# Last attention with both slopes on ScalarE for 15 of 25 tiles, a ring of three halves for the gathered rows, and one-hots shared between ScalarE and VectorE

## What was changed

In the counts stage every fourth group's low one-hots are made by VectorE (two comparisons with the row numbers), the rest by ScalarE as before. In the heads stage the gathered rows lie in a ring of three halves and the wide one-hots in three buffers (the third in rows of H); GpSimd takes its indices straight from SRC and waits only for the message that read a place 12 groups earlier; the loops are unrolled with constant addresses, and the order of the steps on VectorE, TensorE and ScalarE is another. In the head stage, for tiles 10 to 24 of each block, ScalarE adds the terms of both slopes, and VectorE takes the larger of the two in three instructions of 640 columns instead of 15 of 128.

```diff
-        rings = {"c2": 0, "g1": NG // 8}
+        rings = {"c2": 0}
...
                 for s in range(8):
                     n = at(ng, l, it * 8 + s)
-                    if name == "g1":
-                        gate(pool, "pool", sem(name + "_msg_done"), n + 1)
                     gate(pool, "pool", sem("idx_ready"), n + rings[name] * 8 + 1)
                     for c in range(2):
                         pool.indirect_dma_start(G[:, s, c, 0:width], None, table[:, :],
...
-        OHS = [OH, W0B[:, :, :].rearrange("p k f -> p (k f)").rearrange("p (k f) -> p k f", k=8)]
+        OHS = [OH, W0B[:, :, :].rearrange("p k f -> p (k f)").rearrange("p (k f) -> p k f", k=8),
+               H[:, 0:4, :].rearrange("p t f -> p (t f)").rearrange("p (k f) -> p k f", k=8)]
...
+        G3 = [ARENA[:, k:k + 8 * W260].rearrange("p (u c f) -> p u c f", u=4, c=2) for k in (0, 8 * W260, 7488)]
+
+        def heads_pool(pool):
+            for k in range(NG):
+                since(pool, "g1_msg_done", k - 11)
+                for c in range(2):
+                    pool.indirect_dma_start(G3[(k // 4) % 3][:, k % 4, c, :], None, tab260[:, :],
+                                            bass.IndirectOffsetOnAxis(ap=SRC[:, 2 * k + c:2 * k + c + 1], axis=0))\
+                        .then_inc(sem(f"g1_rows{k % 12}"), 16)
+
...
-            def body(half, v, more=True, further=True):
...
-                nc.vector.sem_inc(sem(name + "_z_ready"), 1)
...
+            def messages(half):
+                dve.wait_ge(sem("g1_exp_done"), half * 2 + 2)
-                if more:
-                    neighbours(half + 1)
...
-                    if u == 2 and more:
-                        segments(ch, half + 1)
...
-                nc.vector.tensor_scalar(SLOT[:, 4 * v:4 * v + 4, :].rearrange("p s c -> p (s c)"),
-                                        SRC[:, ds(half * 8 + 16, 8)], 0, None, ALU.add)\
-                    .then_inc(sem("idx_ready"), 4)
-
...
-                add_up(0)
-                add_up(1)
-                if more:
-                    shifts(ch, half + 1, 1 - v)
-                    assert ch.n == K, ch.n
-                add_up(2)
-                add_up(3)
-                if more and further:
-                    onehots(half + 2, v)
...
+            onehots(0)
+            onehots(1)
             neighbours(0)
-            segments(first, 0)
-            shifts(first, 0, 0)
-            assert first.n == KS, first.n
-            with dve.Fori(0, (HALVES - 2) // 4) as it:
-                for q in range(4):
-                    body(it * 4 + q, q % 2)
-            body(HALVES - 2, 0, further=False)
-            body(HALVES - 1, 1, more=False)
-            dve.wait_ge(sem(name + "_cur_stored"), NG + 2)
-
-        def gat_pe(pe, name, heads, d):
+            segments(0)
+            shifts(0)
+            neighbours(1)
+            for half in range(HALVES):
+                if half + 1 < HALVES:
+                    segments(half + 1)
+                exponents(half)
+                messages(half)
+                if half + 1 < HALVES:
+                    shifts(half + 1)
+                if half + 2 < HALVES:
+                    onehots(half + 2)
+                for u in range(4):
+                    add_up(half, u)
+                if half + 2 < HALVES:
+                    neighbours(half + 2)
+            dve.wait_ge(sem("g1_cur_stored"), NG + 2)
...
-            def body(half, v, ring):
-                relatives(half + 1, 1 - v)
-                score_rows(half + 1, 1 - v, ring + v)
-                transposes(half + 1)
-                sums(half, v, (0, 1))
-                ends(half + 1)
-                select(half + 1, 1 - v)
-                sums(half, v, (2, 3))
-                lookups(half + 1, 1 - v)
...
+            for half in range(HALVES):
+                if half + 1 < HALVES:
+                    ends(half + 1)
+                    select(half + 1)
+                sums(half, (0, 1))
+                if half + 1 < HALVES:
+                    lookups(half + 1)
+                sums(half, (2, 3))
+                if half + 2 < HALVES:
+                    relatives(half + 2)
+                    score_rows(half + 2)
+                    transposes(half + 2)
...
-            def body(half, v):
-                narrow(half + 1, 1 - v)
-                relatives(half + 1)
-                weights(half)
-                masks(half + 1)
-                widen(half + 1)
-                ends(half + 1)
-                destinations(half + 1, 1 - v)
-                store(half, v)
...
+            for half in range(HALVES):
+                if half + 1 < HALVES:
+                    ends(half + 1)
+                weights(half)
+                if half + 1 < HALVES:
+                    destinations(half + 1)
+                store(half)
+                if half + 2 < HALVES:
+                    narrow(half + 2)
+                    relatives(half + 2)
+                    masks(half + 2)
+                    widen(half + 2)
+            act.wait_ge(sem("g1_self_in"), 1)
...
                 if g in FIRST:
                     pairs_here(act, FIRST.index(g))
-                since(act, "rows_marked", 2 * g)
+                if g % 4 == 3:
+                    continue
+                since(act, "rows_marked", 2 * (g - g // 4))
                 for c in range(2):
                     last = nc.scalar.activation(APART[:, c, :], IOTA16[:, 0:P], ACT.Abs, bias=PAIR[:, g, c, 0:1])
                 last.then_inc(sem("rows_marked"), 1)
-                act.wait_ge(sem("rows_marked"), 2 * g + 1)
+                act.wait_ge(sem("rows_marked"), 2 * (g - g // 4) + 1)
...
                 for c in range(2):
                     last = nc.vector.tensor_scalar(KOH[:, g % 4, c, :], IOTA16[:, 0:AK], PAIR[:, g, c, 1:2], None,
                                                    ALU.is_equal)
+                    if g % 4 == 3:
+                        last = nc.vector.tensor_scalar(LOW[:, g % 4, c, :], IOTA16[:, 0:P], PAIR[:, g, c, 0:1], 0.0,
+                                                       ALU.add, ALU.is_equal)
...
+        OTHER = [flat_tt[:, 0:FIVE * P].rearrange("p (s d) -> p s d", s=FIVE),
+                 W0B[:, :, :].rearrange("p k f -> p (k f)")[:, 0:FIVE * P].rearrange("p (s d) -> p s d", s=FIVE),
+                 W1S[:, 0:3, :].rearrange("p k f -> p (k f)")[:, 0:FIVE * P].rearrange("p (s d) -> p s d", s=FIVE)]
...
                 for k in range(5):
                     for t in range(k * FIVE, (k + 1) * FIVE):
+                        if k >= 2:
+                            nc.scalar.activation(OTHER[k - 2][:, t % FIVE, :], psE[:, b % 2, 0:P], ACT.Identity,
+                                                 bias=es[:, t:t + 1])
                         last = nc.scalar.activation(WGT[:, b % 3, t, :], psE[:, b % 2, P:2 * P], ACT.Identity,
                                                     bias=es_low[:, t:t + 1])
                     last.then_inc(sem("low_ready"), 1)
...
             def larger(b):
                 for k in range(5):
                     dve.wait_ge(sem("low_ready"), 5 * b + k + 1)
+                    if k >= 2:
+                        part = WGT[:, b % 3, k * FIVE:(k + 1) * FIVE, :]
+                        nc.vector.tensor_tensor(part, part, OTHER[k - 2], ALU.max).then_inc(sem("larger_ready"), 1)
+                        continue
                     for t in range(k * FIVE, (k + 1) * FIVE):
                         tile = WGT[:, b % 3, t, :]
                         last = nc.vector.scalar_tensor_tensor(tile, FULL[b % 2], es[:, t:t + 1], tile, ALU.add, ALU.max)
```

More of the change, by code:

```diff
@@ L520, in segments, with shifts @@
                 nc.vector.tensor_tensor(V["row"][:, 0, :], V["row"][:, 0, :], V["row"][:, 1, :], ALU.mult)\
[L521 to L526, removed]
+                    .then_inc(sem("g1_ends_ready"), 1)
+            def shifts(half):
+                v = half % 2
+                same = SAME[:, half * 4:half * 4 + 4]
+                dve.wait_ge(sem("g1_selected"), half + 1)
                 sel = psE[:, 1, 0:2 * rows_n].rearrange("p (k a h) -> p k a h", k=8, a=2)
@@ L536, in shifts @@
                 ch.step(last)
-                dve.wait_ge(sem(name + "_ed_copied"), half * 4 + 4)
+                dve.wait_ge(sem("g1_ed_copied"), half * 4 + 4)
                 new = lk[:, 1 + 4 * v:5 + 4 * v, :].rearrange("p u h -> p h u")
@@ L541, in shifts @@
                 nc.vector.scalar_tensor_tensor(new[:, H1:H2, :], tmp, 0.2, tmp, ALU.mult, ALU.max)\
-                    .then_inc(sem(name + "_lk_ready"), 1)
-                dve.wait_ge(sem(name + "_lk_ready"), half + 1)
+                    .then_inc(sem("g1_lk_ready"), 1)
+                dve.wait_ge(sem("g1_lk_ready"), half + 1)
                 ch.step(nc.vector.tensor_tensor(V["sc_in"], old, lk[:, 1 + 4 * v:5 + 4 * v, H1:H2], ALU.subtract))
@@ L548, in shifts, with exponents @@
```

(122 more changed lines are left out.)

96 lines of the change are left out of this document (42 added, 54 removed).

## The computation

```python
def _gat(x, src, dst, W, a_src, a_dst, b, heads, ch, concat):
    n = x.shape[0]
    h = (x @ W).reshape(n, heads, ch)
    es = (h * a_src).sum(-1)
    ed = (h * a_dst).sum(-1)
    e = jax.nn.leaky_relu(es[src] + ed[dst], SLOPE)      # SLOPE = 0.2
    m = jax.ops.segment_max(e, dst, num_segments=n)
    w = jnp.exp(e - m[dst])
    den = jax.ops.segment_sum(w, dst, num_segments=n)
    alpha = w / den[dst]
    msg = h[src] * alpha[:, :, None]
    out = jax.ops.segment_sum(msg, dst, num_segments=n)
    out = out.reshape(n, heads * ch) if concat else out.mean(axis=1)
    return out + b
...
h = _gat(x, src, dst, W1, a1_src, a1_dst, b1, HEADS, HID, True)
h = jax.nn.relu(_layernorm(h, ln_g, ln_b))
out = _gat(h, src, dst, W2, a2_src, a2_dst, b2, 1, D_OUT, False)
```

## The kernel as it stood

| | us |
|---|---|
| time, median of 3 (5117.63 to 5122.12) | 5120.23 |
| the profiled execution's own time | 5123.83 |
| its span | 5122.1 |

### Profiler output for the unedited kernel

The page is one execution under the profiler, slowest core; times in us unless marked ns, Lnnn a source line. Parts: engine busy times, 40 slices in busy tenths (PEclk is TensorE's granted clock), DMA queues, the critical chain, the costliest instruction groups (busy, mean ns, idle before and its releaser), DMA issues.

```text
span 5122.1 us, 75429 instructions
## 1 busy us (share of the span) xinstructions
PE 3978.7 (78%) x20336; PEld 3192.3 (62%) x20336; DVE 2812.5 (55%) x9086; ACT 1873.6 (37%) x3957; POOL 1383.3 (27%) x1527
## 2 busy tenths in 40 slices
PE   3666599899487887989989898957777877736676
PEld 1111187788476675888879696946666666525565
DVE  5888722212577775223131414155666666679997
ACT  2999822222100001333334343312333333315554
POOL 2435530000277772000000000004444444311322
PEclk7555599999778776999999998977666666667888
DMA  5333334312233333121313031312222222301111
GB/s 123 84 84 88 85 98 132 110 62 84 60 104 105 105 104 51 65 84 62 103 45 114 34 115 35 110 39 73 63 66 67 65 66 65 48 26 39 39 45 38
DMA packets 225280, 382.11 MB, mean 75 GB/s; under 512 B 64880, under 2 KB 169041, under 8 KB 224843
## 3 DMA queue, kind: packets, MB, share of 16 engines
q1 hardware_dynamic: 153992, 246.75, 14.8%
q0 software_dynamic: 60192, 125.34, 10.8%
q10 hardware_dynamic: 10784, 6.46, 0.6%
HBM read 304.49 MB, written 73.90 MB: 74 GB/s over the span
## 4 chain that ended last, share of the span: by engine, by line
PE 48%; DVE 13%; issue 13%; DMA 5%; POOL 4%; SPq 3%; DVEq 2%; ACT 1%; POOLq 0%; ACTq 0%
PE psO L1101 14%; PE psO L1358 6%; PE psO L1096 6%; POOL ARENA L171 4%; DMA ARENA<-source_rows,SLOT 3%; PE psE L1060 3%; PE psO L228 3%; PE psO L672 2%; SPq L975 2%; PE psO L1105 2%; DMA adjacency_blocks<-ARENA 2%; PE psE L1071 1%; PE psL L1065 1%; PE psX L1065 1%; SPq L976 1%
## 5 line engine op out<-in xcount | busy, mean ns | idle before, releaser
L171 POOL DMA_INDIRECT ARENA<-source_rows,SLOT x928 | 907.7, 978 | 1292.0 <-issue 881.9
L1101 PE MATMUL psO<-ACCR,AFR 128*128 128x256 f32 x3125 | 764.7, 287 | 0.0
L1142 DVE SCALAR_TENSOR_TENSOR H<-psO,st,H 128x256 f32<-128x256 f32 x175 | 84.7, 484 | 1006.6 <-PE psO L1105 788.8
L1101 PEld LDWEIGHTS psO<-ACCR,AFR 128*128 128x128 f32 x3125 | 587.4, 188 | 4.8 <-issue 1.7
L1096 PE MATMUL psO<-ACC,ARENA 128*128 128x257 f32 (+1 forms) x2500 | 546.9, 381 | 20.1 <-ACT ARENA L1006 20.1
L1010 ACT CAST AFR<-ARENA 128x3200 fp32r<-128x3200 uint16 x125 | 358.1, 2869 | 538.1 <-PE psO L1105 538.1
L1096 PEld LDWEIGHTS psO<-ACC,ARENA 128*128 128x128 f32 x2500 | 474.8, 190 | 91.2 <-ACT ARENA L1006 25.9
L228 PE MATMUL psO<-ARENA,OHW 128*128 128x256 f32 x928 | 353.8, 518 | 164.7 <-DVE ATT L202 163.7
L1101 PE MATMUL psO<-RECR,AFR 128*128 128x256 f32 x1750 | 417.6, 281 | 0.0
L292 POOL COPY OH<-X 128x256 f32 (+1 forms) x25 | 10.2, 412 | 1476.8 <-DVEq L1909 1446.5
L228 PEld LDWEIGHTS psO<-ARENA,OHW 128*128 128x128 f32 x928 | 214.4, 255 | 209.9 <-DVE ATT L202 107.7
(11 more groups left out here) (435 smaller groups left out, 7648.1 us busy)
## 6 DMA issues: line engine op xcount, KB each, us to landing
ARENA<-adjacency_blocks SPq DMA_DIRECT2D x150, 800.0 KB, 4.3
adjacency_slots<-ARENA SPq DMA_DIRECT2D x405, 100.0 KB, 1.8
ARENA<-adjacency_slots SPq DMA_DIRECT2D x200, 100.0 KB, 2.0
adjacency_blocks<-ARENA SPq DMA_DIRECT2D x25, 800.0 KB, 3.5
WL<-adjacency_blocks SPq DMA_DIRECT2D x19, 800.0 KB, 4.3
ARENA<-source_rows,SLOT POOLq DMA_INDIRECT x928, 2.8
REC<-adjacency_blocks SPq DMA_DIRECT2D x6, 800.0 KB, 4.3
ACC<-edge_pairs POOLq DMA_DIRECT2D x257, 2.0 KB, 1.9
```

Of the source, the lines that this page charges most:

```text
L171: pool.indirect_dma_start(G[:, s, c, 0:width], None, table[:, :], bass.IndirectOffsetOnAxis(ap=SLOT[:, s, c:c + 1], axis=0))\
L1101: nc.tensor.matmul(psO[:, n % 2, 0:F], AFR[:, n % 2, s, :], rows, start=(s == 0 and part == 0), stop=False)
```

## Expected

VectorE was taken to bound the head stage, ScalarE the counts stage (then VectorE), a loop across engines the heads stage. Effects add: 5120 - 39 - 12 - 15 = 5054 us, range 4965 to 5130.

## On the chip

The kernel now needs 0.74% less time.

The changed kernel takes 5079.93 us (median of 5, 5074.39 to 5095.17) against 5120.23 us (5117.63 to 5123.17): ratio 0.9926, 95% interval 0.9916 to 0.9937. That is a gain of 0.7%, small but clear of the spread of either kernel. The profiled execution took 5077.58 us.

The account below looks back on a forecast made before the run.

Parts of the forecast that it names:

- The head stage, forecast -39 us: Head stage: VectorE bounds it; 15 adds go and 3 joins come, 1.6 us a block over 25 blocks, taken as -39 us.
- The counts stage, forecast -12 us: Counts stage: ScalarE's limit of 1.27 us a group gives way to VectorE's 1.23; 0.03 us over 404 groups, -12 us.
- The stage with four heads, forecast -15 us: Heads stage: two waits removed nearly cancel about 3 us of newly exposed ScalarE work; 0.25 us over 58 halves, -15 us.
- The prediction's way to the other side: Heads stage: low TensorE clock and exposed chain make a half 18 us; 75 us lost against 51 won, 5145 us; slower 0.15.

## Afterwards

### Why the prediction was right in its sum and wrong in two of its terms

The prediction was 5054 us (4965 to 5130), faster with a chance of 0.77; the kernel took 5080 us. Its sum was 66 us of gain, and 46.4 us lie between the two profiles. That the sum came near is luck: two of its three terms missed, by 51 and 75 us, in opposite directions.

**The main cause of the outcome.** The counts stage gives 63 us and the last attention 40 us; the stage with four heads takes 60 us back. With that stage as before and the other two changed the kernel took 5015.02 us, against 5079.93 with all of the change. The loss lies in the new order of the steps, not in the ring of gathered rows: with the ring, the buffers and the unrolled program of the change, but the steps in their old order, the kernel took 4873.47 us. The order alone costs 206 us. And with the new order, but the preparation of the next round moved from behind the last store of a round to ahead of it, it took 4859.53 us. (A round, called a half here, is 4 groups of 256 edges; the stage has 58 of them.)

**The head stage, forecast -39 us, measured -40.** The step was: VectorE is the limit, 15 adds of 0.266 us go and 3 joins of 0.80 us come. A block fell from 19.4 to 17.69 us. The joins start 0.74 us apart rather than 0.80, and ScalarE's 15 more adds stayed hidden, as forecast.

**The counts stage, forecast -12 us, measured -63.** The step that failed: VectorE's busy share, 1.13 us a group, was taken as a floor, with the new comparisons on top, so 1.23 us. (From 1.27 to 1.23 is 0.04 us a group and 16 us in all; the prediction wrote 0.03 and 12.) The engine was waiting between its instructions then, and a record that is followed by a wait is counted in full. Back to back, the next instruction starts 0.08 us before the record of the last one ends, and an ordinary group takes 1.01 us. One such overlap a group makes 0.08 of the 0.12 us between 1.13 and 1.01; what makes the rest is open. One with the two new comparisons takes 1.34 us, so the mean is (3 x 1.01 + 1.34)/4 = 1.09 us; measured 1.11. With VectorE making the low one-hots of every second group, not every fourth, the stage took 480.8 us, against 448.9 as changed; the measured 1.11 us and another 0.33/4 us a group give 482. The Trainium skill, page "Perfetto Trace Analysis", section "Optimizing Scalar/DVE Operations", says that the recorded latency holds a write-acknowledgement part which overlaps with the next instruction; the trace agrees, with 0.32 us recorded and 0.24 us from start to start.

**The stage with four heads, forecast -15 us, measured +60.** The forecast was that two waits go, a new chain of work behind the last add of a half comes, and the two nearly cancel. It was right in its parts: TensorE's wait of 2.1 us a half for the rows went, the wait for the selection fell from 2.0 to 0.5 us, and a chain of store, narrowing, copy, comparison and masks came to light behind the last add, forecast at about 3 us and measured at 2.7. The step that failed is the one that let these cancel and kept TensorE's work as it was. TensorE is idle 3.6 us a half after the change and 3.7 before: the idle times did cancel. But the same instructions take it 14.0 us instead of 12.9, and this is the whole loss: 17.62 instead of 16.55 us a half. Of its busy time 30% lay at the full clock before and 16% after. There was less full-clock time (23% of all time instead of 29%), and more of it met an idle engine (45% instead of 19%), much of it in the gap behind the last add. In a half read in order of time the selection behind that gap ran at half clock, 3.58 us for what another order does in 1.95. The prediction's way to the other side, a half of 18 us from the low clock and the exposed chain, was near in the half and somewhat high in the loss (75 us for 60); the counts stage, undersized in the forecast, is why the kernel became faster all the same.

**What the chain costs.** Taken out of the way whole, together with some other steps, it gave 3.98 us a half: 2.2 us of TensorE's idle time and 1.8 us of faster work. With only the 0.95 us narrowing moved ahead of the stores, the kernel took 5043.02 us and the half fell by 0.72 us: the idle time fell by 0.9 us and the work grew by 0.2 us. The idle time is steady, 3.6 us in both traced executions of the changed stage, so the chain's length is paid about one to one in idle time. The 0.2 us of work is less than the 0.5 us between those two executions and shows nothing. The clock's share goes by how much full-clock time there is and whether it falls on work. This is read from the granted clock beside the work, and from the same stage at 16% and at 22% of its busy time at full clock, which took 14.0 and 13.5 us of work with the same idle time; no run set the clock by itself. Why the chip grants a larger part of the time at full clock in the two fast orders (40% and 45%) is open.

**The ring.** In the old order the ring of three halves, with the unrolled program and the indices read straight from their table, gave 16.42 - 13.93 = 2.5 us a half, more than the 2.1 us of waiting it removed; no run separates these parts. In the new order a kernel with room for two halves took 5075.08 us, no more than with three. The likely reason is that the chain stands beside the wait for the rows and only the later of the two is paid.

### What to carry to other kernels

Judge a reordering by what stands behind the last instruction of each round in every engine's queue: a step for the next round that is queued behind a store which waits for the end of this one is exposed, even if its inputs were ready long before: 0.95 us of such a chain cost 0.9 us of idle time a round here. When work is moved to an engine with waits between its instructions, take its floor from start to start of back-to-back instructions, not from its busy share. And try the parts of a change one by one where they meet in one loop: here a gain of 2.5 us a round and a loss of 3.7 us a round were in the same loop of the same diff.

### What the runs showed of the hardware

TensorE's granted clock stood at 1.00 from 4016 to 4018 us, where the engine was busy 0.00 and 0.62 of the time, and at 0.50 from 4020 on, where it was busy without a gap. In the next gap, from 4035 to 4036 us, it stood at 0.50 with the engine idle. The Trainium skill, page "TensorE: Matmul & The Clock Gate", section "What's actually happening", says that the throttled state is the default and that activity releases it; by that rule the long busy stretch would be the fast one, and this trace does not agree, as it shows the half level through the work from 4020 to 4034 us. The same heads stage, with not one instruction changed, took 17.62 and 17.09 us a half in two executions, with 16% and 22% of TensorE's busy time at the full clock. That is 30 us, and may be behind the wide spread of the changed kernel's times (5074 to 5095 us, against 5118 to 5123 before).
